# Low parts of the weights: made in every step, or made once, kept in memory and loaded

## The edit

The low parts are made in the SECOND step as before and are then also stored to two scratch tensors in device memory. In all later steps they are loaded from there straight into the buffers that TensorE reads: two for gate and up, one for down. The raw loads and subtractions of the later steps are gone. The loop over the MIDDLE steps, a hardware loop before, is written out on all engines.

```diff
+GU_LO, DN_LO = 2, 1
...
-        gu_lo = sb("gu_lo", [P, 2, 2, kd, P], F32R)
-        dn_lo = sb("dn_lo", [P, per, dim], F32R)
+        gu_lo = sb("gu_lo", [P, GU_LO, 2, kd, P], F32R)
+        dn_lo = sb("dn_lo", [P, DN_LO, per, dim], F32R)
+        gu_lo_dram = nc.dram_tensor("gu_lo_dram", (h_tiles, P, 2 * kd * P), F32, kind="Internal").ap()
+        dn_lo_dram = nc.dram_tensor("dn_lo_dram", (groups, P, per, dim), F32, kind="Internal").ap()
...
+            def keep_gu_lo(j):
+                sp.wait_ge(gu_lo_done, j + 1)
+                sp.dma_start(gu_lo_dram[j], flat(gu_lo[:, j % 2].bitcast(F32))).then_inc(gu_lo_stored[j % 2], 16)
...
+            def load_gu_lo(n):
+                if n >= h_tiles * (pairs):
+                    return
+                i, j = 2 + n // h_tiles, n % h_tiles
...
+                sp.wait_ge(up_done, h_tiles + n - GU_LO + 1)
+                b, _ = gu_lo_use(i, j)
+                sp.dma_start(flat(gu_lo[:, b].bitcast(F32)), gu_lo_dram[j]).then_inc(gu_lo_loaded[b], 16)
+
+            def load_dn_lo(n):
...
+                    before = (i, k - DN_LO) if k >= DN_LO else (i - 1, k - DN_LO + groups)
+                    step = MIDDLE if before[0] <= pairs else LAST
+                    sp.wait_ge(down_done, sums(*before, step.fed[-1], step) + 1)
+                b, _ = dn_lo_use(i, k)
+                sp.dma_start(dn_lo[:, b].bitcast(F32), dn_lo_dram[k]).then_inc(dn_lo_loaded[b], 16)
...
             def feed_forward(i, t, step):
...
-                            sp.wait_ge(gu_lo_done, h_tiles * (i - 1) + a + 3)
-                            load_gu(i, j, step)
...
+                        if kind == "up" and step is not SECOND:
+                            load_gu_lo(h_tiles * (i - 2) + a + GU_LO)
...
+                        if kind == "down" and b == step.fed[-1] and step is not SECOND:
+                            load_dn_lo(groups * (i - 2) + a + DN_LO)
...
-            with sp.Fori(2, pairs) as i:
+            for i in range(2, pairs):
                 run(i, MIDDLE, MIDDLE)
...
                 if c == 0 and u == 0:
-                    pe.wait_ge(gu_lo_done, h_tiles * (i - 1) + a + 1)
+                    if i == 1:
+                        pe.wait_ge(gu_lo_done, a + 1)
+                    else:
+                        buffer, count = gu_lo_use(i, a)
+                        pe.wait_ge(gu_lo_loaded[buffer], count)
...
                             if kind == "up":
                                 split_h_lo(i, a, step)
-                                if step is not LAST:
-                                    pool.wait_ge(up_done, h_tiles * (i - 1) + a + 1)
-                                    weights_gu_lo(i, a + 2, step)
...
+                                if step is SECOND and a + 2 < h_tiles:
+                                    pool.wait_ge(up_done, a + 1)
+                                    pool.wait_ge(gu_lo_stored[a % 2], 16 * (a // 2 + 1))
+                                    weights_gu_lo(a + 2)
```

More of the change, by code:

```diff
@@ L164, in build @@
         dn_hi = sb("dn_hi", [P, h_tiles, dim], F32R)
-        gu_raw = sb("gu_raw", [P, 2, kd, P])
+        gu_raw = sb("gu_raw", [P, 2 * kd * P])
         dn_raw = sb("dn_raw", [P, per, dim])
-        gu_lo = sb("gu_lo", [P, 2, 2, kd, P], F32R)
-        dn_lo = sb("dn_lo", [P, per, dim], F32R)
+        gu_lo = sb("gu_lo", [P, GU_LO, 2, kd, P], F32R)
+        dn_lo = sb("dn_lo", [P, DN_LO, per, dim], F32R)
+        gu_lo_dram = nc.dram_tensor("gu_lo_dram", (h_tiles, P, 2 * kd * P), F32, kind="Internal").ap()
+        dn_lo_dram = nc.dram_tensor("dn_lo_dram", (groups, P, per, dim), F32, kind="Internal").ap()
         yt_hi = sb("yt_hi", [P, kd, T_PAIR * P], F32R)
@@ L208, in build @@
         gu_loaded, gu_spare_loaded, dn_loaded = sem("gu_loaded"), sem("gu_spare_loaded"), sem("dn_loaded")
+        gu_lo_stored = [sem("gu_lo_even_stored"), sem("gu_lo_odd_stored")]
+        dn_lo_stored = sem("dn_lo_stored")
+        gu_lo_loaded = [sem(f"gu_lo_loaded{n}") for n in range(GU_LO)]
+        dn_lo_loaded = [sem(f"dn_lo_loaded{n}") for n in range(DN_LO)]
         w_loaded = [sem(f"w_loaded{n}") for n in range(W_BUFFERS)]
@@ L335, in build @@
         pieces = h_tiles + groups
-        w_buffers = [gu_raw[:].rearrange("p u k n -> p (u k n)")] + [
+        w_buffers = [gu_raw[:]] + [
             b.rearrange("p t d -> p (t d)") for b in (dn_raw[:], x_ffn[:, 0:2], x_ffn[:, 2:4], h_full[:], x_att[:, 0:2])]
@@ L342, in pieces_at, with raw_gu, gu_lo_use, dn_lo_use @@
             return [n for n in range(pieces) if t == FIRST.heads[0] + 2 * n // 3]
[L344 to L362, removed]
+        def raw_gu(j):
+            if j % 2 == 1:
+                return x_ffn[:, 0:2].rearrange("p t d -> p (t d)"), gu_spare_loaded, 16 * (j // 2 + 1)
+            return gu_raw[:], gu_loaded, 16 * (j // 2 + 1)
+        def gu_lo_use(i, j):
+            n = h_tiles * (i - 2) + j
+            return n % GU_LO, 16 * (n // GU_LO + 1)
+        def dn_lo_use(i, k):
+            n = groups * (i - 2) + k
+            return n % DN_LO, 16 * (n // DN_LO + 1)
+        def gu_lo_buffer(i, j):
+            return j % 2 if i == 1 else gu_lo_use(i, j)[0]
+        def dn_lo_buffer(i, k):
+            return 0 if i == 1 else dn_lo_use(i, k)[0]
+        def flat(weights):
+            return weights.rearrange("p u k n -> p (u k n)")
         def hi_weights(n):
@@ L399, in fill_stack, with load_gu @@
                                      split[HD * j:HD * j + HD, parts, :].bitcast(F32)).then_inc(stack_loaded[g % 2][j], 16)
-            def load_gu(i, j, step):
-                i, j, step = later(i, j, step)
-                buffer, loaded, _ = raw_gu(i, j, step)
+            def load_gu(j):
+                buffer, loaded, _ = raw_gu(j)
                 sp.dma_start(buffer, gu_w[j].rearrange("p u k n -> p (u k n)")).then_inc(loaded, 16)
@@ L408, in load_dn, with keep_dn_lo @@
                 sp.dma_start(dn_raw[:], dn_w[k]).then_inc(dn_loaded, 16)
+            def keep_gu_lo(j):
+                sp.wait_ge(gu_lo_done, j + 1)
+                sp.dma_start(gu_lo_dram[j], flat(gu_lo[:, j % 2].bitcast(F32))).then_inc(gu_lo_stored[j % 2], 16)
+            def keep_dn_lo(k):
+                sp.wait_ge(dn_lo_done, k + 1)
+                sp.dma_start(dn_lo_dram[k], dn_lo[:, 0].bitcast(F32)).then_inc(dn_lo_stored, 16)
+            def load_gu_lo(n):
+                if n >= h_tiles * (pairs):
+                    return
+                i, j = 2 + n // h_tiles, n % h_tiles
+                if n < GU_LO:
+                    sp.wait_ge(gu_lo_stored[n], 16 * (h_tiles // 2))
+                    sp.sem_inc(sp_passed, 1)
+                sp.wait_ge(up_done, h_tiles + n - GU_LO + 1)
+                b, _ = gu_lo_use(i, j)
+                sp.dma_start(flat(gu_lo[:, b].bitcast(F32)), gu_lo_dram[j]).then_inc(gu_lo_loaded[b], 16)
+            def load_dn_lo(n):
+                if n >= groups * pairs:
+                    return
+                i, k = 2 + n // groups, n % groups
+                if n == 0:
+                    sp.wait_ge(dn_lo_stored, 16 * groups)
+                    sp.sem_inc(sp_passed, 1)
+                    sp.wait_ge(down_done, groups * len(SECOND.fed))
+                elif n >= DN_LO:
+                    before = (i, k - DN_LO) if k >= DN_LO else (i - 1, k - DN_LO + groups)
[3 more added lines that the diff above has]
+                sp.dma_start(dn_lo[:, b].bitcast(F32), dn_lo_dram[k]).then_inc(dn_lo_loaded[b], 16)
             def hand_over(i, tiles):
@@ L438, in feed_forward @@
                     for kind, a, b in ends[step.fed].get((t, part), []):
[L439 to L445, removed]
-                            sp.wait_ge(gu_lo_done, h_tiles * (i - 1) + a + 3)
-                            load_gu(i, j, step)
[L449 to L455, removed]
+                        if kind == "up" and step is SECOND:
+                            if a + 2 < h_tiles:
+                                keep_gu_lo(a + 2)
+                            if a + 4 < h_tiles:
+                                load_gu(a + 4)
+                            if a + 2 == h_tiles:
+                                load_gu_lo(0)
+                            if a + 1 == h_tiles:
+                                load_gu_lo(1)
+                        if kind == "up" and step is not SECOND:
+                            load_gu_lo(h_tiles * (i - 2) + a + GU_LO)
+                        if kind == "down" and b == step.fed[-1] and step is SECOND:
+                            if a + 1 < groups:
+                                keep_dn_lo(a + 1)
+                            if a + 2 < groups:
+                                load_dn(a + 2)
+                            if a + 1 == groups:
+                                load_dn_lo(0)
+                        if kind == "down" and b == step.fed[-1] and step is not SECOND:
+                            load_dn_lo(groups * (i - 2) + a + DN_LO)
             def store(i, step):
```

(68 more changed lines are left out.)

## The program it belongs to

```python
def _L0_ffn_ref(x, w_gate, w_up, w_down):
    gate = jnp.einsum('bsd,hd->bsh', x, w_gate)
    up = jnp.einsum('bsd,hd->bsh', x, w_up)
    gated = jax.nn.silu(gate) * up
    return jnp.einsum('bsh,dh->bsd', gated, w_down)
x = x + _L0_xattn_ref(_layernorm(x, axis=-1), ctx_2048, ctx_2048)
x = x + _L0_ffn_ref(_layernorm(x, axis=-1), L0_ffn_w_gate, L0_ffn_w_up, L0_ffn_w_down)
```

## Where the time went without the edit

| what | value |
| --- | --- |
| time, median of 3 runs | 1512.32 us (1511.31 to 1513.2) |
| span of the profiled execution | 1512.9 us |
| TensorE (PE) busy | 1420.8 us, 94% |
| VectorE (DVE) busy | 1026.8 us, 68% |
| GpSimd (POOL) busy | 756.4 us, 50% |
| of it: gu_lo made from gu_raw | 292.3 us, 121 times, 2416 ns each |
| of it: dn_lo made from dn_raw | 172.8 us, 72 times, 2400 ns each |
| load of gu_raw, 512 KB, 128 times | 3.5 us from issue to landing (median) |
| load of dn_raw, 512 KB, 72 times | 3.6 us from issue to landing (median) |

### Profiler output for the unedited kernel

How to read it: one execution, slowest core, us unless ns; L and a number is a source line. 1 busy time by engine, 2 the same in 40 slices (tenths; PEclk the granted TensorE clock), 3 DMA queues, 4 the chain that set the end, 5 groups by cost and what they waited for, 6 DMA issues and landing times.

```text
span 1512.9 us, 27234 instructions
## 1 busy us (share of the span) xinstructions
PE 1420.8 (94%) x8256; PEld 1152.3 (76%) x8256; DVE 1026.8 (68%) x2618; ACT 558.0 (37%) x1229; POOL 756.4 (50%) x453
## 2 busy tenths in 40 slices
PE   7798889999999999999899998999999999999998
PEld 5587768777778777787687876877777877778797
DVE  5779867776477765778557775777647777564466
ACT  5455424432334323444244432443334442431111
POOL 1256554454455454455455454455545545445555
PEclk9999989999999999999999999999999999999999
DMA  7665636353443435444363443535254353522263
GB/s 260 219 209 153 192 110 181 112 154 91 163 144 113 142 97 184 138 126 140 113 184 104 134 137 126 176 112 154 91 167 144 114 141 95 191 93 97 97 208 114
DMA packets 103322, 216.31 MB, mean 143 GB/s; under 512 B 16656, under 2 KB 47376, under 8 KB 102288
## 3 DMA queue, kind: packets, MB, share of 16 engines
q1 hardware_dynamic: 99728, 201.92, 43.2%
q10 hardware_dynamic: 3456, 12.58, 2.3%
HBM read 150.99 MB, written 8.39 MB: 105 GB/s over the span
## 4 chain that ended last, share of the span: by engine, by line
PE 71%; DVE 10%; issue 8%; POOL 5%; DMA 3%; SPq 1%; ACT 0%; DVEq 0%; POOLq 0%; ACTq 0%
PE down_ps L618 20%; PE gate_ps L635 18%; PE up_ps L635 17%; PE pt_ps L563 5%; PE pv_ps L577 4%; PE score_ps L553 3%; POOL gu_lo L1044 3%; PE turn_ps L526 2%; POOL dn_lo L1050 2%; DVE y_in L723 2%; DMA gu_raw<-gu_dram 2%; DVE x_in L697 2%; PE score_ps L547 1%; DVE heads_out L772 1%; SPq L398 1%
## 5 line engine op out<-in xcount | busy, mean ns | idle before, releaser
L1044 POOL TENSOR_TENSOR gu_lo<-gu_raw,gu_hi 128x1024 fp32r<-128x1024 f32 x121 | 292.3, 2416 | 153.3 <-DMA gu_raw<-gu_dram 152.3
L1036 POOL TENSOR_TENSOR h_lo<-h_full,h_hi 128x512 fp32r<-128x512 f32 (+1 forms) x144 | 179.5, 1247 | 241.0 <-ACT h_hi L960 240.6
L931 ACT ACTIVATE pt_hi<-pt_ps 128x384 f16<-128x384 f32 x256 | 124.9, 488 | 330.3 <-PE pt_ps L563 329.7
L734 DVE CUSTOM_DVE_ANT_0 probs<-score_ps,mask 128x128 f32<-128x128 f32 (+1 forms) x512 | 161.6, 353 | 124.2 <-PE score_ps L553 105.6
L635 PE MATMUL gate_ps<-yt_hi,gu_hi 128*128 128x512 f32 (+1 forms) x576 | 222.7, 387 | 14.7 <-DVE h_full L787 8.1
L1050 POOL TENSOR_TENSOR dn_lo<-dn_raw,dn_hi 128x1024 fp32r<-128x1024 f32 x72 | 172.8, 2400 | 121.4 <-PE down_ps L618 115.6
L635 PE MATMUL gate_ps<-yt_lo,gu_hi 128*128 128x512 f32 (+1 forms) x576 | 223.9, 389 | 0.0
L635 PE MATMUL gate_ps<-yt_hi,gu_lo 128*128 128x512 f32 (+1 forms) x576 | 223.7, 388 | 0.0
L635 PE MATMUL up_ps<-yt_lo,gu_hi 128*128 128x512 f32 (+1 forms) x576 | 220.7, 383 | 0.0
L635 PE MATMUL up_ps<-yt_hi,gu_lo 128*128 128x512 f32 (+1 forms) x576 | 220.7, 383 | 0.0
L635 PE MATMUL up_ps<-yt_hi,gu_hi 128*128 128x512 f32 (+1 forms) x576 | 216.8, 376 | 3.9 <-DVE h_full L795 3.9
(11 more groups left out here) (97 smaller groups left out, 2466.7 us busy)
## 6 DMA issues: line engine op xcount, KB each, us to landing
gu_raw<-gu_dram SPq DMA_DIRECT2D x128, 512.0 KB, 3.5
stacks<-split SPq DMA_DIRECT2D x720, 64.0 KB, 2.0
dn_raw<-dn_dram SPq DMA_DIRECT2D x72, 512.0 KB, 3.6
x_in<-x_dram SPq DMA_DIRECT2D x16, 512.0 KB, 5.8
ctx_in<-ctx_dram SPq DMA_DIRECT2D x16, 512.0 KB, 7.7
out_dram<-x_ffn SPq DMA_DIRECT2D x30, 256.0 KB, 3.6
x_att<-x_dram SPq DMA_DIRECT2D x7, 1024.0 KB, 5.5
x_ffn<-x_att SPq DMA_DIRECT2D x7, 1024.0 KB, 4.9
```

The costliest lines, as they stand in the source:

```text
L734: dve.tensor_tensor_reduce(probs[:, t % 2, lo:hi], score_ps[:, tile * 2 * P:tile * 2 * P + hi - lo], mask[:, m:], -SCALE, -NEG, ALU.add, A ...
L931: act.activation(pt_hi[:, t % 2, :], pt_ps[:, 0:3 * P], ACT.Copy, scale=P_SCALE).then_inc(pt_hi_done, 1)
L1036: pool.tensor_tensor(h_lo[:, j % per, columns(step)], h_full[:, j % 2, columns(step)], h_hi[:, j % per, columns(step)].bitcast(F32), ALU.s ...
L1044: pool.tensor_tensor(gu_lo[:, j % 2].rearrange("p u k n -> p (u k n)"), raw, gu_hi[:, j].bitcast(F32).rearrange("p u k n -> p (u k n)"), A ...
```

## On the chip

Slower: a run takes 19.8% more time than it did.

The changed kernel takes 1812.24 us (1804.61 to 1816.48, 4 runs) against 1512.32 us before (1511.31 to 1513.2, 4 runs): a ratio of 1.198, 95% interval 1.1951 to 1.201. It is slower by 300 us.

The account below looks back on a forecast made before the run. The prediction took TensorE's product order to bound the middle steps, with late loads stalling it: about 21 us in each of six middle steps (126 us) plus some 9 us in the last step with heads gave 1647 us; predicted 1645, range 1560 to 1705.

Parts of the forecast that it names:

- 28 to 36 us of stalls: Each middle step: TensorE waits for late low-part loads at gates 6 and 8 and at the others, 28 to 36 us.
- 6 to 12 us given back: Each middle step: loop-turn waits of up to 2.6 us end and y_in comes 2.5 us earlier; 6 to 12 us back.
- net about 21 us: Each of six middle steps: stalls less what is taken back leave about 21 us of loss, 126 us together.
- TensorE sets the time, GpSimd doesn't: Middle steps: TensorE, busy 94% of the span, sets the time by its product order and does not wait for GpSimd.
- A stall of 10 us before gate 6 and 7.5 us before gate 8: Middle step: twelve stack copies, 8.4 us to issue, delay the loads; TensorE stalls 10 us, then 7.5 us more.
- 10 to 18 us for all other gates of a step: Step start, behind 1 MB of x, and fills of ticks 4, 20 and 28: stalls estimated at 10 to 18 us together.
- the gates of an even up: For even j, only 24 products, some 7 us, lie between the end of up j and gate j+2.
- The last step with heads: Last step with heads: a loss of some 9 us, added to that of the six middle steps.
- TensorE's waits for y_in: With GpSimd free, VectorE's y_in should come earlier: 2.5 us per step gained.
- The other side: Loads mostly land in time because SyncE issues faster; only gains remain, about 1475 us; chance 0.05 for faster by over 0.2%.

## Afterwards

### Why the prediction had the side and the mechanism right, and the size wrong

The main cause of the loss: after the change a low part may be loaded only when the up product that reads its buffer has ended, one gate before the part is needed. SyncE issues that load in program order, behind a stack fill: behind the fill's own wait for VectorE and behind twelve copies that took 7.7 to 9.1 us to issue in the step read. TensorE stands still before the gate: 273.8 us in all, where before it waited 1.8 us for the same parts, and in the longer stalls its clock falls to half. Giving the same loads one more buffer, with SyncE's order as it was, took the time from 1812.2 to 1485.9 us; issuing them from ScalarE took it to 1504.4 us; only moving them ahead of the fill in SyncE's program took it to 1603.5 us (one run).

The sum for one middle step, forecast and measured. The forecast: 28 to 36 us of stalls, nothing for the clock, 6 to 12 us given back, net about 21 us. Measured, as the mean of six steps: 41.1 us of stalls (246.3 in all) and 12.2 us for slower work, less 9.6 us given back, net 43.7 us.

- **TensorE sets the time, GpSimd doesn't: right.** GpSimd lost 434 of its 756 us busy and the kernel became slower.
- **A stall of 10 us before gate 6 and 7.5 us before gate 8: right in size.** They measured 9.70 and 8.09 us. The start of gate 8 was read 0.5 us late: its first product is at 473.87 in the chain of the kernel before, and 478.4 plus 3.5 less 473.9 gives 8.0 us. The reason was only partly right. The forecast laid the late load to the issuing of the copies; of the 13.9 us by which the load for gate 6 was late, SyncE issued copies for 7.7 and stood for 6.2 us in the fill's wait for VectorE's split. The rows of the kernel before had that wait in them, so the size came out.
- **10 to 18 us for all other gates of a step: too small.** For gates 2, 3, 10, 12 and 13 one step measured 9.65, 2.98, 4.25, 1.50 and 2.93 us, 21.3 together. The gate at the start of a step, behind 1 MB of x, was as dear as gate 6. Gates 3 and 13 have twice the products in front of them that the forecast counted for the gates of an even up, and stalled all the same: the load for gate 3 left 26 us after its buffer was free, 15 of them spent in the fill's wait.
- **No term for the clock: the step that failed, and the largest part missing from the sum; the stalls of the point above are the second.** The forecast took a stall as lost once, for its own length. With the loop alone written out the six middle steps take 1037.2 us, with TensorE busy for 1014.5 at a granted clock of 1.00; the changed kernel has it busy for 1087.6 us at 0.91, with the same 5858 products. These 73 us, 12.2 per step, come on top of the standing. In one step, stretches of 3 to 6 us after a long stall ran at 0.50 to 0.87 of the clock, with products 0.43 us apart and not 0.23. The windows behind five stalls of that step, each length times what the clock lacked, give about 11 us (3.0, 2.0, 1.6, 3.0 and 1.7).
- **6 to 12 us per step given back: right.** It was 9.6 us: 6.6 of waits that the kernel before had in a step, nearly all gone, and 3.0 of clock that the loop's turn had cost. The loop gave 5.8 us of it, as its own run shows (34 us in all). TensorE's waits for y_in, which the forecast put at 2.5 us per step, were 1.7 us in each middle step before and are gone. The net of 21 us had taken back about 11.
- **No term for the last step: wrong.** It has no stack fill, but its gate and up products have 256 columns, so the 24 between up j and gate j+2 pass in half the time, some 2.8 us at 0.12 us each, less than the 4.3 us of a landing. It stalls seven times, 1.3 to 4.5 us, and takes 89.0 us where it took 69.5. With the loads on ScalarE it still takes 84.0; with the third buffer 68.3. The last step with heads lost 15.2 us, forecast 9.
- **The other side, loads that land in time and 1475 us: refuted** for the kernel as changed. With a third buffer, so that they do land in time, it is 1485.9 us, and the old kernel with the loop written out takes 1476.6: no part of a gain over the kernel before is shown to come from the scratch tensors. Why the third buffer's kernel is 9 us slower than that wasn't tried. Its six waits for a down part are 22.4 us, but the loop alone leaves 22.7 us of standing in the same six steps.

The kernel is 165 us beyond the forecast sum. Six middle steps have 73 us of it in the clock, 54 in stalls beyond 32 us each and 8 in less given back; the last step has 19.5, the last step with heads 6 and the stretch up to the first store 4.6 us.

### What to carry to other kernels

When a buffer that was refilled by a nearby engine is refilled by a transfer instead, count the products between the end of its last reader and its next reader, and set against them the landing plus everything that the issuing engine does in front of it in program order, its waits for other engines as well as its issuing. Here twelve small copies took 7.7 us to issue, twice what the load behind them took to land (3.6 us), and the wait ahead of them took another 6.2 us. And price a long stall of TensorE above its own length: here about 12 us of slower work came with 41 us of stalls in a step. Where a change has two parts, run them apart: a harmless-looking loop rewrite hid 34 us of a 336 us loss.

### What the runs showed of the hardware that was not expected

- One turn of a hardware loop of this size cost TensorE 2.55 and 0.97 us of waiting and a mean clock of 0.62 over the next 9 us; written out, the code of six steps ran 5.8 us per step faster, with the clock at 1.00. No cost of the longer code was seen.
- SyncE takes longer to issue a 64 KB copy within on-chip memory (12 in 7.7 to 9.1 us in the step read, 0.64 to 0.76 us each) than a 512 KB load from memory (0.3 to 0.6 us each in the same step).
- In one step of the changed kernel a stall of 2.98 us left the clock at 1.00 behind it (485.4 to 490.0 us), and one of 2.93 us was followed by 0.73 (627.8 to 634.0 us). Over its span, from the first store on, all 29 stalls of 3.64 us and more had a mean clock of 0.50 to 0.76 over the 6 us behind them, the eight of 1.46 to 2.20 us had 1.00, and the twelve of 2.26 to 3.13 us went either way.
- 512 KB of low parts from the scratch tensor landed in 4.3 us (median), the raw pieces in 3.5 us. Why was not looked into.

The windows behind the third point, kernel after:

```profile
485.40:490.00 4.60, 4.54 (x27) 1.00 0.36 141
...
627.80:634.00 6.20, 6.20 (x30) 0.73 0.26 101
```
